# A recurrent layer with routed experts: the front reordered on four engines, and TensorE's filler products of ones taken out

**Profiler page.** The page is one execution under the profiler, slowest core; times in us unless marked ns, Lnnn a source line. Parts: engine busy times, 40 slices in busy tenths (PEclk is TensorE's granted clock), DMA queues, the critical chain, the costliest instruction groups (busy, mean ns, idle before and its releaser), DMA issues.

```text
span 172.2 us, 3949 instructions
## 1 busy us (share of the span) xinstructions
PE 156.8 (91%) x1065; PEld 133.2 (77%) x1065; DVE 117.2 (68%) x406; ACT 89.2 (52%) x194; POOL 101.8 (59%) x174
## 2 busy tenths in 40 slices
PE   0159998999999999999999999999999999899991
PEld 0059877897884356766469999999999999899990
DVE  3999695789999999656576335263656655567744
ACT  3678687310003654264765566676766666574410
POOL 8888678606777777777801778754454455444200
PEclk9999999999999999999999999999999999999999
DMA  5999995000111111114366778788878898974073
GB/s 169 330 309 244 184 312 249 0 0 31 35 63 47 47 47 65 47 63 134 131 169 152 217 222 251 219 235 247 275 221 270 239 281 259 293 219 148 11 241 122
DMA packets 26822, 29.26 MB, mean 170 GB/s; under 512 B 3364, under 2 KB 18597, under 8 KB 26673
## 3 DMA queue, kind: packets, MB, share of 16 engines
q1 hardware_dynamic: 24224, 24.42, 50.5%
q0 software_dynamic: 2144, 4.26, 7.1%
q10 hardware_dynamic: 432, 0.33, 0.6%
HBM read 19.75 MB, written 9.45 MB: 170 GB/s over the span
## 4 chain that ended last, share of the span: by engine, by line
PE 79%; DVE 8%; DMA 5%; ACT 3%; issue 2%; SPq 0%; POOLq 0%; DVEq 0%
PE bank L1396 19%; PE bank L1409 18%; PE bank L1166 6%; PE bank L1168 6%; PE bank L1167 6%; PE bank L1327 4%; PE bank L1318 3%; PE bank L1304 3%; PE bank L1196 3%; DMA xn<-gate_rows 2%; PE bank L1385 2%; PE bank L1207 2%; PE bank L1337 2%; DVE st L836 2%; DMA x_sb<-x_dram 2%
## 5 line engine op out<-in xcount | busy, mean ns | idle before, releaser
L632 POOL DMA_INDIRECT gate_rows<-rot,token x35 | 34.6, 990 | 35.4 <-DVE rot L1099 31.9
L1396 PE MATMUL bank<-xsT,up_t 128*128 128x128 f32 x312 | 41.6, 277 | 0.9 <-DVE token L1087 0.4
L616 POOL DMA_INDIRECT sorted_rows<-xn,slot x32 | 32.6, 1018 | 15.8 <-issue 9.5
L1409 PE MATMUL bank<-down_w,hT 128*128 x312 | 41.2, 275 | 0.0
L1396 PEld LDWEIGHTS bank<-xsT,up_t 128*128 128x128 f32 x312 | 37.9, 192 | 2.0 <-DVE token L1087 1.6
L1409 PEld LDWEIGHTS bank<-down_w,hT 128*128 128x128 f32 x312 | 38.0, 192 | 0.0
L1099 DVE SCALAR_TENSOR_TENSOR rot<-th,bank 128x128 f32<-128x128 f32 x39 | 11.2, 287 | 33.8 <-ACT th L803 33.8
L800 ACT ACTIVATE hT<-bank 128x512 f32<-128x512 f32 x39 | 23.3, 597 | 17.2 <-PE bank L1396 17.2
L739 ACT ACTIVATE blk<-bank,obias 128x512 f32<-128x512 f32 x8 | 5.5, 686 | 24.3 <-PE bank L1304 20.4
L803 ACT ACTIVATE th<-bank 128x128 f32<-128x128 f32 x39 | 10.8, 277 | 14.0 <-PE bank L1409 12.8
L792 ACT ACTIVATE s_sb<-s_sb,fnmr,frstd 128x128 f32<-128x128 f32 x32 | 15.5, 483 | 0.0
(11 more groups left out here) (231 smaller groups left out, 316.1 us busy)
## 6 DMA issues: line engine op xcount, KB each, us to landing
up_t<-w_dram SPq DMA_DIRECT2D x39, 256.0 KB
xs_in<-sorted_rows SPq DMA_DIRECT2D x39, 66.0 KB
sorted_rows<-fill SPq DMA_DIRECT2D x4, 594.0 KB, 10.5
x_sb<-x_dram SPq DMA_DIRECT2D x8, 256.0 KB, 4.3
down_w<-w_dram SPq DMA_DIRECT2D x1, 2048.0 KB, 13.0
xn<-gate_rows SPq DMA_DIRECT2D x8, 256.0 KB, 4.8
out_dram<-x_sb SPq DMA_DIRECT2D x7, 256.0 KB, 3.8
gate_rows<-rot,token POOLq DMA_INDIRECT x35, 4.0
```

What stands on the lines that cost most here:

```text
L616: G.indirect_dma_start(out=xs_dram, out_offset=bass.IndirectOffsetOnAxis(ap=slot[:, n:n + 1], axis=0), in_=xn[:, n, :], in_offset=None).th ...
L632: G.indirect_dma_start(out=gate_dram, out_offset=bass.IndirectOffsetOnAxis(ap=token[:, t:t + 1], axis=0), in_=gate[:, t % GRING, :], in_of ...
L1396: last = mm(ps_up[t % 2][:, c * P:(c + 1) * P], up_t[:, t % URING, c * P:(c + 1) * P], xsT[:, t % 2, :], start=True, stop=True)
L1409: last = mm(dst, hT[:, t % RING, c * P:(c + 1) * P], down_w[:, bass.ds(e + c * D, D)], start=(c == 0), stop=(c == HC - 1))
```

**Starting point.**

- median of 3 runs: 173.78 us (173.12 to 174.05)
- profiled execution, its own time: 173.9 us
- its span in the profile: 172.2 us
- TensorE (PE) busy: 156.8 us, 91%
- VectorE (DVE) busy: 117.2 us, 68%
- ScalarE (ACT) busy: 89.2 us, 52%
- GpSimd (POOL) busy: 101.8 us, 59%
- chain that ended last: PE 79%, DVE 8%, DMA 5%, ACT 3%, issue 2%
- filler products (L1196): 42, 4.9 us busy
- normalising on ScalarE, L674: 18 rows, 484 ns each
- normalising on GpSimd, L555: 7 rows, 983 ns each

**Computes.**

```python
def reference(x, ...):                       # x: 16 x 256 x 128, f32
    xn = _layernorm(x)
    s = lru(xn, ...)                         # below
    g = _silu(moe(xn, W1, W2, Wg, bg))       # below
    return x + s * g

def lru(x, W_in, b_in, params_log, W_mid, b_mid, w1_w, w1_b, w2_w, w2_b, ln_g, ln_b):
    u = einsum('btd,edh->ebth', x, W_in) + b_in
    in_r, in_i, o = u
    nu, theta, gamma = exp(params_log)
    lam = exp(complex(-nu, theta))
    h = linear recurrence over t: h[t] = lam * h[t-1] + gamma * (in_r + i in_i)[t]
    out = h.real @ W_mid[0] + b_mid[0] - h.imag @ W_mid[1] - b_mid[1] + o
    y = gelu(out @ w1_w + w1_b) @ w2_w + w2_b + out
    return layernorm(y) * ln_g + ln_b

def moe(x, W1, W2, Wg, bg):                  # 8 experts, D 128, H 512, top 1
    expert = argmax(x @ Wg + bg)
    return gelu_tanh(x @ W1[expert]) @ W2[expert]
```

**Modification.** All 42 filler products go, as both of their counts become 0. The rows to normalise are dealt anew: ScalarE has 21 instead of 18, VectorE 1 instead of 7, GpSimd 10 instead of 7. VectorE computes the angle ahead of the second block's statistics and writes the lower parts of the router's weights later. TensorE no longer waits for those ahead of the first transposes. ScalarE loads the square root's table by hand and takes the deviation of the second pair ahead of the second block's rows. GpSimd writes `fold` and `place_id` later, and all its rows come ahead of the small products that make `gw`. TensorE's logits and transposes change places, `m` is made ahead of the last quarter of the first early sums, and VectorE writes the lower part of `m` and `obias` behind `onehot` instead of behind `rotate(0)`.

```diff
--- before.py
+++ after.py
@@ -67,9 +67,9 @@
     RBITS = 6
     RSLOT = 1 << RBITS
     AHEAD = 3
-    ACT_ROWS = (2, 4, 4, 3, 1, 0, 3, 1)
-    DVE_ROWS = (2, 0, 0, 0, 2, 2, 0, 1)
-    POOL_ROWS = (0, 0, 0, 1, 1, 2, 1, 2)
+    ACT_ROWS = (4, 4, 3, 3, 2, 2, 2, 1)
+    DVE_ROWS = (0, 0, 0, 0, 0, 0, 0, 1)
+    POOL_ROWS = (0, 0, 1, 1, 2, 2, 2, 2)
     HV = CH // 2
     STD_AFTER = (1, 5)
     NORM_AT, MUL_AT, SUM_AT = 4, 8, 18
@@ -77,8 +77,8 @@
     LAST = NB - 1
     DIRECT = 4
     NSC = NTILE - DIRECT
-    WARM = 10
-    WARM_FIRST = 16
+    WARM = 0
+    WARM_FIRST = 0
     WARM_CARRY = 56
     XB = 4
     assert D == P and K * 2 == P and H == 512 and E == 8 and NB == 8
@@ -252,6 +252,8 @@
         filled = sem("filled")
         wgZ_ready = sem("wgZ_ready")
         fold_ready = sem("fold_ready")
+        places_ready = sem("places_ready")
+        table_bm = sem("table_bm")
         lgT_done = sem("lgT_done")
         lgT_ready = sem("lgT_ready")
         wgH_ready = sem("wgH_ready")
@@ -514,8 +516,6 @@
                             base=0, pattern=[[1, P]], channel_multiplier=-1)
             G.iota(e_minus[:], pattern=[[1, E]], base=-E, channel_multiplier=0,
                    allow_small_or_imprecise_dtypes=True)
-            G.iota(place_id[:], pattern=[[1, CH], [CH, P]], base=LAST * CH * P, channel_multiplier=0,
-                   allow_small_or_imprecise_dtypes=True)
             G.iota(tile_no[:], pattern=[[0, 1]], base=1, channel_multiplier=1,
                    allow_small_or_imprecise_dtypes=True)
             G.iota(e_code[:], pattern=[[1, E]], base=-E * (NTILE - 1), channel_multiplier=0,
@@ -528,15 +528,6 @@
             mark(G.memset(pw[:, 1, :, 0:1], 1.0))
             mark(G.memset(tab[:, 1, 0:1], 1.0))
 
-
-            link(G.memset(fold[:], 0.0))
-            for a in range(2):
-                ins = G.affine_select(out=fold[:], in_=fold[:], compare_op=ALU.not_equal, fill=1.0,
-                                      base=-2 * E * (NB - 1) - a * E, pattern=[[2 * E, NB], [-1, E]], channel_multiplier=1)
-                if a == 0:
-                    link(ins)
-                else:
-                    ins.then_inc(fold_ready, 1)
 
 
             for bb in range(2):
@@ -578,7 +569,18 @@
             extend_pw(1)
             extend_pw(2)
             G.tensor_scalar(glam[:, :, :], pw[:, :, 1, :], pexp[:, 2:3], None, ALU.mult).then_inc(lam_ready, 1)
+            normalise(2)
             normalise(3)
+            link(G.memset(fold[:], 0.0))
+            for a in range(2):
+                ins = G.affine_select(out=fold[:], in_=fold[:], compare_op=ALU.not_equal, fill=1.0,
+                                      base=-2 * E * (NB - 1) - a * E, pattern=[[2 * E, NB], [-1, E]], channel_multiplier=1)
+                if a == 0:
+                    link(ins)
+                else:
+                    ins.then_inc(fold_ready, 1)
+            for bb in range(4, NB):
+                normalise(bb)
 
             pool.wait_ge(wmid_in, 16)
             G.tensor_scalar(gw[:, 0, :], wm[:, 0, :], pexp[:, 2:3], None, ALU.mult)
@@ -589,9 +591,9 @@
             mark(G.tensor_tensor(lamb[:, :, :], lamt[:, 0, :, :], lamt[:, 1, :, :], ALU.add))
             pool.wait_ge(pool_step, count[0])
             G.tensor_tensor(lamt[:, 0, :, 0:2], lamb[:, :, 0:2], lamb[:, :, 2:4], ALU.add).then_inc(gw_ready, 1)
-            for bb in range(4, NB):
-                normalise(bb)
             pool.wait_ge(gw_ready, 1)
+            link(G.tensor_tensor(bm[:], bmid_c[:, 0:1], bmid_c[:, 1:2], ALU.subtract))
+            G.tensor_tensor(bm[:], bm[:], bin_c[:, 2:3], ALU.add).then_inc(table_bm, 1)
             mark(G.tensor_tensor(vbias[:, 0:2], lamt[:, 0, :, 0], lamt[:, 0, :, 1], ALU.add))
 
             link(G.tensor_copy(tab[:, :, 1], pw[:, :, 0, CH]))
@@ -603,9 +605,7 @@
             for hf in range(2):
                 mark(G.memset(carry[hf].rearrange("p c (b k) -> p (c b) k", k=K)[:, :, 0:1], 0.0))
             pool.wait_ge(decay_ready, 1)
-            mark(G.memset(bk(decay)[:, :, 0:1], 0.0))
-            link(G.tensor_tensor(bm[:], bmid_c[:, 0:1], bmid_c[:, 1:2], ALU.subtract))
-            G.tensor_tensor(bm[:], bm[:], bin_c[:, 2:3], ALU.add).then_inc(table_ready, 1)
+            G.memset(bk(decay)[:, :, 0:1], 0.0).then_inc(table_ready, 1)
 
 
             pool.wait_ge(filled, 16 * (RING + 1))
@@ -626,6 +626,8 @@
 
             inverse_std(0)
             inverse_std(1)
+            G.iota(place_id[:], pattern=[[1, CH], [CH, P]], base=LAST * CH * P, channel_multiplier=0,
+                   allow_small_or_imprecise_dtypes=True).then_inc(places_ready, 1)
             pool.wait_ge(gate_zero, 16)
             for t in range(NSC):
                 pool.wait_ge(gate_ready, t + 1)
@@ -680,43 +682,48 @@
                 S.copy(x_h[:, :, bb * P:(bb + 1) * P],
                        ps_x[bb % XB][:, :].rearrange("p (j c) -> p j c", j=CH)).then_inc(xH_ready, 1)
 
+            def load_table(func):
+
+                S.activation(unread[:], eps_c[:], func)
+
+
+            def carry_parts(l):
+                S.mul(wtmp[:, 0, l - 1, :], wm[:, 1, :], glam[:, 2, l:l + 1])
+                S.mul(wtmp[:, 1, l - 1, :], wm[:, 1, :], glam[:, 1, l:l + 1]).then_inc(wtmp_ready, 1)
+
             act.wait_ge(eps_ready, 1)
             normalise(0)
+            load_table(ACT.Sqrt)
+            deviation(1)
             normalise(1)
-            deviation(1)
             upper_x(0)
             normalise(2)
             deviation(2)
+            normalise(3)
             upper_x(1)
-            normalise(3)
+            S.copy(v_h[:, 0, :, :], wi[:, 0:2, :])
             normalise(4)
-            S.copy(v_h[:, 0, :, :], wi[:, 0:2, :])
+            upper_x(2)
+            normalise(5)
+            deviation(3)
+            upper_x(3)
             act.wait_ge(vT_done, 1)
             S.copy(v_h[:, 1:3, :, :], ps_vT[0][:, :])
             S.copy(v_h[:, 3, :, :], ps_vT[1][:, 0:2 * D]).then_inc(vH_ready, 1)
-            upper_x(2)
-            deviation(3)
-            upper_x(3)
+            normalise(6)
+            normalise(7)
             upper_x(4)
-            normalise(6)
             upper_x(5)
-            normalise(7)
             upper_x(6)
-            upper_x(7)
-
             act.wait_ge(lam_ready, 1)
             act.wait_ge(wmid_in, 16)
-
-            def carry_parts(l):
-                S.mul(wtmp[:, 0, l - 1, :], wm[:, 1, :], glam[:, 2, l:l + 1])
-                S.mul(wtmp[:, 1, l - 1, :], wm[:, 1, :], glam[:, 1, l:l + 1]).then_inc(wtmp_ready, 1)
-
             carry_parts(1)
             carry_parts(2)
+            upper_x(7)
             carry_parts(3)
+            carry_parts(4)
             act.wait_ge(lgT_done, 1)
             S.copy(lgT[:, :, :], ps_lg[:, :].rearrange("p (j q) -> p j q", j=CH)).then_inc(lgT_ready, 1)
-            carry_parts(4)
             S.mul(decay, pw[:, 1, 1, 0:1].broadcast_to([P, COLS]), mag[:, 1:2]).then_inc(decay_ready, 1)
             act.wait_ge(row_in, 16 * 3)
             S.mul(g_row[:], g_row[:], 0.5).then_inc(row_ready, 1)
@@ -725,11 +732,6 @@
             S.copy(m_h[:, :, :], ps_m[:, :]).then_inc(mH_ready, 1)
             act.wait_ge(bc_ready, CH)
             S.copy(bc_h[:, :, :, :], bc_w[:, :, :, :]).then_inc(bcH_ready, 1)
-
-            def load_table(func):
-
-                S.activation(unread[:], eps_c[:], func)
-
 
             def evict_o(b):
 
@@ -872,7 +874,6 @@
 
             V.memset(wg_wide.bitcast(F32), 0.0).then_inc(wgZ_ready, 1)
             stats(0)
-            stats(1)
 
             dve.wait_ge(exp_ready, 1)
             link(V.tensor_scalar(angi[:], pexp[:, 1:2], 1.0 / TWO_PI, None, ALU.mult))
@@ -885,25 +886,23 @@
             link(V.scalar_tensor_tensor(out=ang[:, 3:4], in0=ang[:, 5:6], scalar=-1.0, in1=ang[:, 5:6],
                                         op0=ALU.mult, op1=ALU.max))
             V.tensor_scalar(ang[:, 4:5], ang[:, 3:4], -1.0, TWO_PI / 4, ALU.mult, ALU.add).then_inc(ang_ready, 1)
+            stats(1)
             stats(2)
-            normalise(0)
             stats(3)
-            dve.wait_ge(wgH_ready, 1)
-            lower(wg_l, wg[:].unsqueeze(1).broadcast_to([P, NB, E]), wg_h).then_inc(wgL_ready, 1)
             stats(4)
+            inverse_std(1)
             stats(5)
-            inverse_std(1)
             dve.wait_ge(lam_ready, 1)
             dve.wait_ge(const_ready, 1)
             V.tensor_tensor(diag, ident[:].unsqueeze(1).unsqueeze(1).broadcast_to([P, 3, CH - 1, P]),
                             pw[:, :, 1, 1:CH].unsqueeze(3).broadcast_to([P, 3, CH - 1, P]), ALU.mult).then_inc(diag_ready, 1)
+            dve.wait_ge(wgH_ready, 1)
+            lower(wg_l, wg[:].unsqueeze(1).broadcast_to([P, NB, E]), wg_h).then_inc(wgL_ready, 1)
             stats(6)
+            inverse_std(2)
             stats(7)
-            inverse_std(2)
             lower_x(0)
-            normalise(4)
             lower_x(1)
-            normalise(5)
             lower_x(2)
```

(37 more changed lines are left out.)

**After the run.** New time over old: 0.992, so faster.

The kernel after took 172.48 us in the median of 20 runs, the kernel before 173.61 us on the same chips; the ratio is 0.992, with a 95% interval from 0.989 to 0.995. The medians are over all runs, while the ratios leave out executions in the chip's slower state (5 of the 20 of the kernel after), so small differences are read from the ratios. In the profiled execution the span went from 172.2 to 170.8 us.

A forecast was written before the change was run, and what follows sets the result against it. The last block's logits were taken to set the end, with TensorE, ScalarE and VectorE nearly full ahead of them: 2.5 us gained less 1.3 us for the clock, about 1.2 us faster, 172.6 us, range 170.9 to 175.8 us.

The forecast's parts named there:

- the clock: TensorE in the front: without fillers, full rate only at about 20 us, charged 1.3 us to the path.
- TensorE's dense stretch: TensorE's unbroken work in the front, from the `v` products: can start at about 14.4 us, 2.2 us earlier.
- GpSimd's rows of normalising: GpSimd's last rows in the front: five back to back, ending near 24 us instead of 24.5 us.
- the front's last block: Last block's logits, behind which TensorE hardly idles: about 2.5 us earlier, before the charge for the clock.
- what the fillers cost: Fillers on the front's chain up to 16.59 us: 4.5 us together, of which 2.2 us saved at TensorE's dense stretch.
- the front's gain carries to the end: After 27.9 us TensorE hardly idles, so the end moves by what the last block's logits move.
- The strongest way to the other side: Front at half rate until 26 us or later: last logits 2 to 3 us later, 176.2 us; chance of slower 0.28.

**Why the prediction was right in its number and wrong in three of its steps.**

The prediction forecast 172.6 us and 172.48 us was measured. The number was luck in good part: a cost of the clock set too high and a loss in the tail that was not foreseen cancelled. It was right that TensorE's dense stretch would begin at 14.4 us (14.40), and that GpSimd's rows of normalising would be done by 24 us (22.9, though eight ran in a row and not five). It forecast that the front's last block would come 2.5 us earlier, less 1.3 us for the clock, so 1.2 us. With the clock's cost in it, 2.4 us were measured at that block's lower part and 2.7 us at the start of the tiles of experts.

**The main cause.** The reordering makes the kernel faster. With the 42 filler products (ones with ones, a result that nobody reads) kept, it alone took 170.95 us, 0.989 of before, and began the tiles 3.0 us earlier (85.51 us instead of 88.50). Taking the fillers out gave part of that back. In the new order it cost 0.6 us by the ratios (0.989 and 0.992, with intervals that overlap), 1.5 us in the medians and 2.1 us in the profiled spans. Done alone in the old order it took 175.47 us against 173.48 us, 1.013 of before.

**Step that failed: the clock.** The prediction charged 1.3 us for TensorE at half rate until about 20 us. The full rate came at about 16.8 us in the kernel after, against 16.3 us before. From the first `v` product to the first product of the logits took 4.5 us, where it took 3.6 us with the fillers kept (15.00 to 18.61 us, nearly all at full rate). But without the fillers that stretch also began 0.6 us earlier, so only 0.3 us was left of it, at its end and at the tiles (85.81 us and 85.51 us). A kernel that begins at 14.4 us at full rate was not run, so how much of the 0.9 us lies on the path stays open. The estimate took the 5.8 us that TensorE had worked in before as a time that had to be worked again without a gap; in the kernel after there were only 2.4 us of dense work ahead of the rise. A kernel with 40 fillers placed ahead of it, with gaps between, rose at about 17.7 us. The Trainium skill ("TensorE: Matmul & The Clock Gate", Part 1) says that the gate's window runs freely, so that the same work meets the rise at differing places. The traces agree: three kernels that have the same front and differ only behind it rose at 16.5, 16.8 and 17.3 us.

**Step that failed: what the fillers cost.** The prediction counted the fillers' end at 16.59 us as part of the delay, and a dense stretch 2.2 us earlier as part of the gain. With the fillers alone removed from the old order, the stretch began 1.7 us earlier, ran at half rate until 18.5 us, and the tiles began at 88.63 us, no earlier than before (88.50). What the fillers took there they also gave back. So the gain in the front is the reordering's. Its parts are fewer rows of normalising on VectorE, a ScalarE that no longer idles for `v`, and the blocks' parts written in another order; what each of them gives was not run.

**Step that failed: the front's gain carries to the end.** It carries to the last scatter of gates by GpSimd (issued at 156.29 us instead of 159.68), but that scatter then took 4.36 us to land instead of 2.22, and the last reload, the last group's sums and the store all hang on it. What the traces point to is when a piece of TensorE's program is fetched. One packet of 16 KB of instructions, 1.24 us long, ran just ahead of the scatter's last two packets, which began within 15 ns of its end; that all three used one DMA engine is inferred from this. Without the 84 instructions of the fillers, TensorE comes to its next packet of instructions later in the tiles, and it falls right on that scatter: in the old order the last such packet ran from 155.6 to 156.6 us with the fillers and from 162.1 to 163.5 us without them, a change of TensorE's program alone. Five observations bear this out:

- Of the ten kernels, the two that lack the fillers and have nothing in their place have the long tail (4.48 and 4.43 us from the scatter to the reload), and the other eight do not (2.34 to 3.15 us).
- 40 fillers that neither raised the clock earlier nor shortened the front removed it: the kernel took 170.91 us, 0.987 of before.
- 50 fillers far from the front removed it as well.
- 84 instructions of waits without any work, hidden behind long products, brought the kernel after to 171.36 us, 0.984 of before, with 3.15 us from scatter to reload.
- The packet was still near in three of the eight. With the fillers kept in the new order it ran from 156.0 to 157.0 us, and two packets of the scatter before the last began at its end, which cost the last one little (2.70 us to the reload). With the 50 fillers it held up an earlier scatter, and with the hidden waits the last two, as far as the times tell.

So in the profiled execution the sum was 2.7 us won in the front and 0.7 us in the tiles, less 2.1 us lost in the tail, 1.3 us, where the prediction had 2.5 us less 1.3 us for the clock.

**What stays open.** The price of the long tail in the median is not settled. The profiled executions show 2.1 us. By the ratios, four kernels of the new order that lack the long tail (fillers kept, 40 fillers, 50 fillers ahead of the tiles, hidden waits) put it at 0.3, 1.1, 0.8 and 1.1 us, once the differing starts of their tiles are taken off. Each kernel was profiled once, so it is also not known in how many executions the packet meets the scatter.

In the old order, a short tail did not bring back the time. With 84 waits in the front the reload came 2.34 us behind the scatter and the kernel took 1.008 of before, with the waits hidden 2.35 us and 1.011; without fillers or waits it was 1.013. In the profile of the kernel with hidden waits, VectorE waits 1.45 us for an earlier reload of gates and TensorE 1.08 us behind it. Whether a packet of instructions makes that reload late, or the missing fillers cost something else in the old order, is open.

The strongest way to the other side, half rate until 26 us and 176.2 us, did not come: after gaps of 3.5 and 2.1 us the rise came 2.4 us into the dense stretch.

**What to carry to other kernels.**

Take the gain of a reordering from the start of the next stage, then follow it to the end and name what hangs on the last transfer: here 2.1 of the 3.4 us that reached the last scatter were lost on it, in the profiled execution. When the number of instructions on an engine changes, its instruction packets can move onto a transfer behind it, as here from 156 us to 162 us, so compare the landing time of the transfers that the end waits for, and read two adjoining short windows of the transfers when one of them is late. Fillers that stand in idle time or in the shade of another wait may cost nothing, and removing them may gain nothing: here the tiles began at 88.63 us without them and at 88.50 us with them.

**What the runs showed of the hardware that was not expected.**

- One packet of 16 KB of instructions takes 0.9 to 2.0 us and comes every 8 to 16 us in the tiles, mostly 11 to 13. A small scatter whose last two packets began only as it ended landed 2.1 us later (4.36 us instead of 2.22).
- 40 products of ones between 5.6 and 12.2 us, with gaps of about 1 us and less and four transposes between them, did not bring TensorE to its full rate before 17.6 us. The windows of the profile read a granted clock of 1.00 even there (10.4 to 15.7 us, before and after); only the durations tell: a transpose takes 0.21 us at half rate and 0.11 us at full rate.
- A wait for a semaphore that is long set is not free on TensorE: 20 instructions of two waits each ahead of the first weight transposes moved them by 0.8 us in one kernel (5.63 to 6.45 us) and by 1.7 us in another (5.24 to 6.98 us).
